# Turning the normalised rows with DMA transposes instead of TensorE transposes in the multiplication stage of an attention and LoRA kernel

**Trace summary.** How to read it: one execution, slowest core, us unless ns; L and a number is a source line. 1 busy time by engine, 2 the same in 40 slices (tenths; PEclk the granted TensorE clock), 3 DMA queues, 4 the chain that set the end, 5 groups by cost and what they waited for, 6 DMA issues and landing times. The chain is left out here.

```text
span 3231.4 us, 39054 instructions
## 1 busy us (share of the span) xinstructions
PE 3107.0 (96%) x14899; PEld 1702.5 (53%) x14899; DVE 2068.1 (64%) x2799; ACT 1116.5 (35%) x1760; POOL 1688.9 (52%) x759
## 2 busy tenths in 40 slices
PE   5999999999999999999948999999999999999999
PEld 3566566566565665665524444444444444444444
DVE  5899999999889998999943343343344344334312
ACT  4666565666566665555311010110111011011100
POOL 6888898898888988988622122122112112212210
PEclk8999999999999999999969999999999999999999
DMA  6334434434344454343257223232222323322110
GB/s 227 122 117 151 160 116 160 145 132 163 134 156 160 143 170 145 113 150 115 71 169 264 103 84 111 87 106 101 105 91 90 117 75 111 108 104 89 66 53 27
DMA packets 145621, 396.74 MB, mean 123 GB/s; under 512 B 12272, under 2 KB 28784, under 8 KB 129904
## 3 DMA queue, kind: packets, MB, share of 16 engines
q1 hardware_dynamic: 145456, 394.43, 35.2%
HBM read 308.15 MB, written 86.25 MB: 122 GB/s over the span
## 5 line engine op out<-in xcount | busy, mean ns | idle before, releaser
L1313 PE MATMUL ps<-w_hi,h_hi 128*128 128x512 f16 x2048 | 777.4, 380 | 4.1 <-DVE xt L1425 4.1
L1314 PE MATMUL ps<-w_lo,h_hi 128*128 128x512 f16 x2048 | 776.8, 379 | 0.0
L1315 PE MATMUL ps<-w_hi,h_lo 128*128 128x512 f16 x2048 | 776.7, 379 | 0.0
L1199 POOL TENSOR_TENSOR xt<-xt,vl 128x2048 f32<-128x2048 f32 x32 | 144.1, 4505 | 998.8 <-DMA xt<-x_scratch 732.5
L809 PE MATMUL ps<-op,it 128*128 128x512 f32 x1024 | 447.5, 595 | 12.8 <-DVE op L955 12.8
L734 PE MATMUL ps<-wt,fp 128*128 128x512 f16 x1536 | 338.5, 380 | 1.4 <-DVE wt L922 1.4
L1315 PEld LDWEIGHTS ps<-w_hi,h_lo 128*128 128x128 f16 x2048 | 200.5, 98 | 242.3 <-issue 1.0
L1313 PEld LDWEIGHTS ps<-w_hi,h_hi 128*128 128x128 f16 x2048 | 200.7, 98 | 240.4 <-issue 8.0
L809 PEld LDWEIGHTS ps<-op,it 128*128 128x128 f32 x1024 | 195.3, 191 | 247.5 <-issue 230.8
L1314 PEld LDWEIGHTS ps<-w_lo,h_hi 128*128 128x128 f16 x2048 | 200.5, 98 | 227.7 <-issue 0.6
L1425 DVE SCALAR_TENSOR_TENSOR xt<-ps,w_back,xt 128x512 f32<-128x512 f32 x128 | 95.9, 749 | 350.9 <-PE ps L1315 349.8
(11 more groups left out here) (176 smaller groups left out, 5836.2 us busy)
## 6 DMA issues: line engine op xcount, KB each, us to landing
sg<-lora_ab SPq DMA_DIRECT2D x112, 512.0 KB, 4.3
cg<-ctx SPq DMA_DIRECT2D x32, 1024.0 KB, 5.2
xv<-x SPq DMA_DIRECT2D x32, 1024.0 KB, 5.3
x_scratch<-xv SPq DMA_DIRECT2D x32, 1024.0 KB, 6.2
xt<-x_scratch SPq DMA_DIRECT2D x32, 1024.0 KB, 5.0
out<-xt SPq DMA_DIRECT2D x32, 1024.0 KB, 3.9
xg<-x SPq DMA_DIRECT2D x30, 1024.0 KB, 8.4
xrow<-x SPq DMA_DIRECT2D x24, 1024.0 KB, 6.0
```

The costliest lines, as they stand in the source:

```text
L1199: nc.gpsimd.tensor_tensor(xt[:, k, :], xt[:, k, :], vl[:, :], ALU.add).then_inc(vl_ok, 1)
L1313: nc.tensor.matmul(ps[:, c, :], h_hi[:, k, i, :], w_hi[:, i, cols], start=(i == 0), stop=False)
L1314: nc.tensor.matmul(ps[:, c, :], h_hi[:, k, i, :], w_lo[:, i, cols], start=False, stop=False)
L1315: last = nc.tensor.matmul(ps[:, c, :], h_lo[:, k, i, :], w_hi[:, i, cols], start=False, stop=(i == KT - 1))
```

**Old kernel.**

| what | us |
|---|---|
| median of 3 runs (lowest, highest) | 3232.16 (3230.66, 3232.26) |
| the profiled execution, whole | 3233.24 |
| its span, first to last instruction | 3231.4 |
| multiplication stage, first load to the end | 1671.2 to 3231.4 |
| PE busy, share of the span | 96% |
| DVE, POOL, ACT busy, share of the span | 64%, 52%, 35% |

**Computes.**

```python
x = x + autocorrelation(layernorm(x), ctx, ctx)      # FFT correlation, top 12 lags, weighted shifts of ctx
x = x + ffn(layernorm(x), gate, kernel, bias, lora_A, lora_B, lora_A_shared, lora_B_shared)

def ffn(x, ...):                                     # x: [8, 512, 2048], kernel: [2048, 2048]
    base = x @ kernel + bias
    A, B = gate @ lora_A, gate @ lora_B              # per batch: [32, 2048] and [2048, 32]
    return base + (x @ A.T) @ B.T + (x @ lora_A_shared.T) @ lora_B_shared.T
```

**Change tried.** The normalised row is split into float16 halves before it is turned, with the tokens still on partitions, in two halves `q` of 1024 columns. ACT writes the high half into a new buffer `h16` (one buffer for both q), DVE subtracts it from `h` and writes the rest over the first bytes of the same part of `h` (`h_rest[q]`). Each of the two float16 halves then goes through a DMA transpose from SBUF to SBUF, issued by ACT, into `h_hi` or `h_lo`; that makes four per tile. ACT's order is: convert q = 0, issue its transpose, wait for DVE's rest, issue its transpose, wait until the first transpose has landed (it read `h16`), and the same for q = 1. `adapter_in` waits for all four; PE's transposes and their place in its order go. ACT's loop over batches 1 to 6 is written out instead of being a loop of the device, as it already was for PE.

```diff
+            h16 = sb("h16", [P, D // 2], FP16, st)
+            h_rest = [h[:, q * D // 2:(q + 1) * D // 2].bitcast(FP16)[:, 0:D // 2] for q in range(2)]
...
                         if later(b, t):
-                            act.wait_ge(ht_spec, 4 * n)
+                            act.wait_ge(s_hl[0], 16 * n)
+                            act.wait_ge(s_hl[1], 16 * n)
                         nc.scalar.activation(h[:, :], xt[:, k, :], ACT.Identity, bias=nb2[:, 0:1], scale=rs2[:, 0:1]).then_inc(h_ok, 1)
 
                     def high_of_h(b, t):
                         n, k = TT * b + t, t % 2
                         if later(b, t) and later(b, t - 1):
                             act.wait_ge(y_spec, 4 * n - 4)
-                        for q in range(4):
-                            act.wait_ge(ht_spec, 4 * n + q + 1)
-                            nc.scalar.activation(h_hi[:, k, 4 * q:4 * q + 4, :], ps[:, 4 + q, :].rearrange("p (c t) -> p c t", t=P),
-                                                 ACT.Copy).then_inc(hi_ok, 1)
+                        act.wait_ge(h_ok, n + 1)
+                        for q in range(2):
+                            if q or later(b, t):
+                                act.wait_ge(s_hh, 32 * n + 16 * q)
+                            nc.scalar.activation(h16[:, :], h[:, q * D // 2:(q + 1) * D // 2], ACT.Copy).then_inc(hi_ok, 1)
+                            act.wait_ge(hi_ok, 2 * n + q + 1)
+                            act.dma_start_transpose(h_hi[:, k, q * KT // 2:(q + 1) * KT // 2, :], h16[:, :]).then_inc(s_hh, 16)
+                            act.wait_ge(lo_ok, 2 * n + q + 1)
+                            act.dma_start_transpose(h_lo[:, k, q * KT // 2:(q + 1) * KT // 2, :], h_rest[q]).then_inc(s_hl[q], 16)
...
-                    with act.Fori(1, B - 1) as b:
+                    for b in range(1, B - 1):
...
-                    def transposes(b, t):
-                        n = TT * b + t
-                        pe.wait_ge(h_ok, n + 1)
+                    def adapter_in(b, t):
+
+                        n, k = TT * b + t, t % 2
+                        pe.wait_ge(s_hh, 32 * n + 32)
+                        for q in range(2):
+                            pe.wait_ge(s_hl[q], 16 * n + 16)
                         if later(b, t):
                             pe.wait_ge(d_ok, 4 * n)
-                        for q in range(4):
-                            for c in range(4):
-                                i = 4 * q + c
-                                last = nc.tensor.transpose(ps[:, 4 + q, c * P:(c + 1) * P], h[:, i * P:(i + 1) * P], ident[:, :])
-                            last.then_inc(ht_spec, 1)
-
-                    def adapter_in(b, t):
-
-                        n, k = TT * b + t, t % 2
-                        pe.wait_ge(hi_ok, 4 * n + 4)
-                        pe.wait_ge(lo_ok, 4 * n + 4)
...
                         chunk(b, t, 1, gated)
-                        if more:
-                            transposes(*nxt)
                         chunk(b, t, 2, gated)
...
                     def rest_of_h(b, t):
-                        n, k = TT * b + t, t % 2
-                        for q in range(4):
-                            dve.wait_ge(hi_ok, 4 * n + q + 1)
-                            nc.vector.tensor_tensor(h_lo[:, k, 4 * q:4 * q + 4, :], ps[:, 4 + q, :].rearrange("p (c t) -> p c t", t=P),
-                                                    h_hi[:, k, 4 * q:4 * q + 4, :], ALU.subtract).then_inc(lo_ok, 1)
+                        n = TT * b + t
+                        for q in range(2):
+                            dve.wait_ge(hi_ok, 2 * n + q + 1)
+                            nc.vector.tensor_tensor(h_rest[q], h[:, q * D // 2:(q + 1) * D // 2], h16[:, :], ALU.subtract).then_inc(lo_ok, 1)
```

More of the change, by code:

```diff
@@ L1102, in build @@
             bias_ok = sem("bias_ok", st)
-            ht_spec = sem("ht_spec", st)
+            s_hh = sem("s_hh", st)
+            s_hl = [sem(f"s_hl{k}", st) for k in range(2)]
             hi_ok = sem("hi_ok", st)
@@ L1346, in step @@
                             adapter_in(*nxt)
-                    transposes(0, 0)
                     bounds(0, 0, 0)
```

**Outcome.** Run time went down by 1.3%.

The changed kernel takes 3189.68 us (median of 4 runs, 3188.06 to 3191.63) against 3232.09 us for the kernel before on the same chip: a ratio of 0.987, with a 95% interval of 0.9853 to 0.9887. It is 42.4 us faster. The profiled execution took 3188.06 us, 45.2 us less than that of before.

A forecast was written before the change was run, and what follows sets the result against it. PE was taken to bound the kernel, with ACT and DMA mostly idle. 3233.24 - 54.3 - 3.0 + 21 + 4.5 + 3 = 3204.4 us profiled, 3203 us as median; range 3172 to 3350, the forecast's own 3185 to 3226.

The forecast's parts named there:

- 31 x 1.75 + 3.0: PE's list: 1.75 us of transposes in 31 tiles and 3.0 us of waits for banks removed, together 57.3 us.
- the wait of 4.10 us: PE's idle time for DVE, itself waiting for adapters' loads, after the first tile; it lost 1.5 us more to the clock.
- X: How long ACT is held to issue one transposing DMA: taken as 2.92 us, lower bound 0.42 us.
- D: Time from a transposing DMA's issue to its landing: taken as X + 2.1 = 5.0 us, lower bound 2.1 us.
- for the equal number of pieces: Issue time of 2.92 us taken from a weight load of 1024 pieces, as a transpose also has 1024.
- all hidden: Rival: issue and landing near a plain DMA, whole 57.3 us kept, first tile's delay absorbed, 3175 us; chance 0.20.
- the likeliest case: The forecast itself: X of 2.1 to 3.7 us, giving 3185 to 3226 us; chance 0.35.
- The t = 3 tiles: Last tile of a batch, 7 times: PE waits 2.6 or 3.6 us, 21 us in all, plus 4.5 us of clock.
- 2X + D: Issues and landing before `adapter_in`: 10.9 us, allowed 17.3 us in ordinary tiles and 8.3 us in last tiles of a batch.
- DVE's sums: Adapter sums behind DVE's second rest: `finish(3)` just hidden with 0.8 us left; from X = 3.7 PE waits in 14 tiles.
- The first tile: Stage start: `adapter_in` 9.1 us later, 7.4 after less transposing, mostly absorbed by PE's old wait and clock loss; 3 us counted.
- rival of slow transposes: Rival: each transpose takes 13.4 us to land, second conversion late, 3547 us, or 4300 if ACT is held; chance 0.20.

The follow-up runs named there:

- run 7: Changed kernel with the row split and turned in four quarters of 512 columns, eight transposes per tile instead of four: 3323.76 us, 1.0284 of the kernel before.
- run 3: Changed kernel with ACT doing the second conversion 2 extra times per tile, each waiting for the one before: 3217.55 us.
- run 4: Changed kernel with ACT doing the second conversion 5 extra times per tile, each waiting for the one before: 3336.98 us, 1.0323 of the kernel before.
- run 8: Changed kernel with POOL's bias addition cut to the first 32 of 2048 columns, the others' bias left out: 3186.38 us in a single run.
- run 1: Changed kernel with the very first tile turned on TensorE again, the other 31 by DMA: 3182.55 us, 0.9848 of the kernel before.
- run 5: Changed kernel with the first two tiles turned on TensorE, the others by DMA: 3177.81 us, 0.983 of the kernel before.
- run 6: Changed kernel with two tiles on TensorE, and the gate and second batch's first two adapter loads earlier in the load queue: 3172.74 us, 0.9813 of the kernel before.
- run 2: Changed kernel with loads of weight columns 512 and up held until the first tile's four transposes landed: 3197.93 us, 0.9896 of the kernel before.

**Why the prediction was right, and where it wasn't.**

**What bounds the kernel: right.** What PE no longer does was gained in full: the period fell from 47.26 to 45.51 us, by the 1.75 us of the transposes. From the second tile's first chunk on the time fell by 57.3 us, which is the prediction's 31 x 1.75 + 3.0, but by chance. Behind that chunk stood the transposes of 30 tiles (52.5 us) and the three waits (3.3 us with the slower clock around them, less the one new wait), and 1.6 us are the slower clock that had followed the wait of 4.10 us. The 31st turn lies in the first tile, where the prediction took its 1.75 us off once more (9.1 to 7.4); it counted them twice. ACT's loop, written out together with the change, was not run alone. It can hardly hide a gain: PE had no waits in the steady state before but these three, 3.0 us.

**X and D: wrong, both too large.** X was 1.25 us, not 2.92, and D 3.2 us, not 5.0. The step that failed is "for the equal number of pieces": run 7 shows that the pieces hardly count in the issue (1.205 against 1.249 us), and what the weights' rows showed was an issue that stood behind other loads. The lower bound, 0.42 and 2.1 us, was too low as well. Among the weights' loads a transposing issue too took up to 3.99 us. The true values lie inside the bounds of the prediction, nearer to the plain DMA, so the case "all hidden" is what happened in the steady state, and not the likeliest case, which asked for X of 2.1 to 3.7 us. The conversions and subtractions took 1.06 and 1.21 us instead of 1.15 and 1.28.

The Trainium skill's page Advanced Engine Details and Errata, section X-Bar Transpose (TRN2), which calls such transposes as fast as regular DMAs, comes out roughly right in landing: 3.2 us against 2.1 us for a plain transfer of 256 KB from SBUF to HBM. The Trainium skill's page VectorE: DVE Perf Modes, section The three transpose paths, gives 1309 ns for one block. The prediction's estimate from it, 10.5 us for eight blocks one after the other, doesn't agree: the eight blocks of a transfer land together in 3.2 us when nothing stands ahead of them.

**The t = 3 tiles: right in the limit, wrong in the sum.** The 21 us of waits and the 4.5 us of clock were zero, since 2X + D was 5.7 us and under 8.3. That these tiles pay when the chain grows is what runs 3, 4 and 7 show, with seven waits of `adapter_in` in runs 4 and 7 and five in run 3. That they pay first isn't shown: with 2.2 us more on the chain (run 3) they waited 4.8 us in all, and the tiles behind DVE's sums 17.8 us. (An X longer by 2.2 us would weigh three times in the t = 3 tiles and once in the sums; no run made X longer.) The limit itself was somewhat too wide: with 1.2 us left it was about 7 us in the tightest of the seven tiles.

**DVE's sums: right, but thinner than stated.** The prediction gave `finish(3)` 0.8 us at X = 2.92, hence 2.5 us at 1.25. In the 14 tiles (t = 0 and 1) DVE was idle for 0 to 2.0 us before `finish(3)`, and one tile waited 0.4 us. The stretched subtraction is not the main reason: without it (run 8) the idle time was 0 to 1.6 us. What grew is the sums' own waiting for their loads, from 81.0 to 100.7 us in all from 1780 us on. The prediction had kept it as it was, and no run changed it alone.

**The first tile: wrong, too small.** 3 us were predicted, 14.1 came (19.4 at `adapter_in`, less the wait of 4.1 us, less the 1.6 us of clock behind it, plus 0.4 us of slower clock in the tile itself). Two errors: D was taken as that of the steady state, while these transfers landed after 9.0 to 11.4 us behind the weights; and the second conversion's wait for the first landing, which the prediction did have in its rival of slow transposes, was left out of this step. Both put together are 10.2 + 1.06 + 3.02 + 9.8 us on the path. The absorption was there as described, 5.7 us for the wait and its clock loss. Run 1 shows that mending the path is not enough: with the second tile's transfers still among the loads the first sum came some 6 us late, and run 5, without them, had it in time. A second buffer for `h16` would take the wait for the first landing away; it wasn't tried, so what it would give stays open. Run 8 shows only that an earlier issue need not land as much earlier there: 2.1 us at the issue became 0.3 us at the landing.

**The sum.** For the profiled execution 3204.4 us were predicted and 3188.1 measured, 16.3 us less: 25.5 too many for the t = 3 tiles, 11.1 too few for the first tile, 1.7 us that lie ahead of the stage, and 0.2 us in the waits. (The medians are 13 us apart: this execution lies 1.6 us below the median of its kernel, and 1.1 us had been taken off for the median.) The errors ran against each other, so the total looks better than its parts. That 3189.7 us falls into the forecast's own range, 3185 to 3226, is luck: by the steady state alone it belongs to "all hidden", and the first tile's missing 11 us lifted it back. What the prediction named as signs for the fast side, issues under 1.5 us, is what came; that 3175 us was not reached is due to the first tile, and run 6, which mends it and also gets rid of most of the wait of 4.10 us, took 3172.7.

**What to carry to other kernels.**

A step moved off the bounding engine was worth its time on that engine's list here, 1.75 us per tile, as long as its new chain fitted the slack of each kind of tile; work out that slack per kind (ordinary, last of a batch, first), because a chain some 5 us longer (runs 4 and 7) turned a gain of 1.3% into a loss of 3%. Transfers that are hidden in the steady state aren't hidden where a stage starts with its big loads: there they wait behind the loads and delay them too, so the first tiles are best left on the engine. When an unknown duration is bounded by other rows, ask whether it scales with pieces or comes once per instruction; here that alone was a factor of two. Read the longest of a row as well as its median: the 3095 ns of the earlier trace rows told of POOL's hold on DVE before the change was made.

**What the runs showed of the hardware that was not expected.**

- A transposing DMA from SBUF to SBUF of 128x1024 float16 holds ACT's queue for 1.25 us, one of 128x512 for 1.20 us. Their median landing is 3.2 and 2.5 us. With the weights' loads ahead of them those of 1024 columns took 9 to 15 us.
- A float32 subtraction on DVE with both operands in SBUF takes 1.22 us, and up to 3.25 us (5.53 us in the first tile of run 2) beside float32 additions on POOL; the kernel before's, of half the columns and with a PSUM operand, took 0.67 to 0.69 us in all of its 128.
- A DVE operation of 0.16 us on two columns took 3.46 us beside POOL's bias addition, in every t = 3 tile, and 0.16 us again without that addition (run 8).
- Idle times of PE cost more than themselves: 100 us of waits (run 4), spread over 22 places of up to 6.9 us, came with a mean granted clock of 0.97 and some 45 us more.
- Transfers of two queues delay each other both ways: with the second tile's transposes of 256 KB among the adapters' loads the first sum came at 77.35 us after the mark (run 1), without them at 70.3 (run 5).
